# Attention groups of a transformer kernel: pieces reordered, ropes in three products, the mask added by VectorE, the remainder's P times V products stacked

### Which function is being tuned?

```python
# x (4, 256, 256); context (4, 1601, 256); 16 heads in 4 groups that share keys; head size 128
q = rms_norm((x @ wq).reshape(B, L, 16, 128), q_norm_w)
k = rms_norm((x @ wk).reshape(B, L, 4, 128), k_norm_w)
v = (x @ wv).reshape(B, L, 4, 128)
k_ctx = rms_norm((h_ctx_kv @ wk_ctx).reshape(B, T, 4, 128), k_norm_w)
v_ctx = (h_ctx_kv @ wv_ctx).reshape(B, T, 4, 128)
q = q * cos + rotate_half(q) * sin
k = k * cos + rotate_half(k) * sin
k_full = repeat(concatenate([k_ctx, k], axis=1), 4, axis=2)
v_full = repeat(concatenate([v_ctx, v], axis=1), 4, axis=2)
scores = einsum('blhd,bmhd->bhlm', q, k_full) / sqrt(128) + mask    # causal on the own keys
out = softmax(scores) @ v_full
x = x + out.reshape(B, L, 2048) @ wo
```

### What does the change do?

- The mask on the diagonal tile of the own keys was a fourth kind of matmul into the last bank of scores. It is now added by DVE, in one instruction that also takes the maximum of those 128 columns; a second reduction takes the other columns of the bank.
- Of the remainder's three products (high P with high V, high P with low V, low P with high V), 65 rows each, two are left: the free 63 rows under the high halves hold a copy of the first 63 of high P against low V, and the other 2 rows go under the low halves. POOL makes the copies of P with two more instructions per unit, SP moves the rows of V with three small DMAs per group.
- The pieces come in another order (own keys and remainder last), and the tables of jobs and of POOL's work are new. Two pieces are made two groups ahead, where it was one.
- A rope's two half products that went to POOL or DVE one by one are one instruction.

```diff
@@ -65,34 +65,38 @@
...
-PIECES = ["q0", "q1", "self", "rem"] + [("ctx", i) for i in range((CT - 1) // 2)]
+PIECES = ["q0", "q1"] + [("ctx", i) for i in range((CT - 1) // 2)] + ["self", "rem"]
 NP = len(PIECES)
 STAGES = 4
-KQ_STEPS = 5
-JOBS_AT = [[("out", 0), ("out", 1), ("piece", 1)],
-           [("piece", 2), ("piece", 3), ("piece", 4)],
-           [("piece", 5), ("q", 0), ("piece", 6)],
-           [("piece", 7), ("piece", 8)],
-           [("piece", 9), ("kq", 5), ("kq", 4)],
-           [("kq", 1), ("kq", 2), ("kq", 3), ("q", 1)],
-           [("out", 2), ("out", 3)],
-           [("piece", 0)]]
+KQ = [1, 2, 3, 4, 5]
+JOBS_AT = [[("out", 0), ("out", 1), ("piece", 2), ("q", 0)],
+           [("piece", 3), ("piece", 4)],
+           [("piece", 5), ("kq", 1), ("piece", 6)],
+           [("piece", 7), ("kq", 2), ("out", 2)],
+           [("piece", 8), ("kq", 3), ("piece", 9), ("q", 1)],
+           [("piece", 0), ("kq", 4), ("kq", 5)],
+           [("piece", 1)],
+           [("out", 3)]]
 JOB_LIST = [j for jobs in JOBS_AT for j in jobs]
 RING = [j for j in JOB_LIST if j[0] != "q"]
-PREP_SCALES = [(0,), (1,), (2,), (3,), (4, 5), (6, 7), (8, 9)]
-PREP_JOBS = [("piece", 0)] + [j for j in JOB_LIST if j[0] != "out"]
+SCALES = [(0,), (1,), (2, 3), (4, 5), (6, 7), (8, 9)]
+assert [sum({"q0": REP, "q1": REP, "self": LT, "rem": 1}.get(PIECES[p], 2) for p in ps) for ps in SCALES[:-1]] == 5 * [REP]
+NEXT = [("piece", 0), ("piece", 1)]
+PREP_JOBS = [("piece", 0), ("piece", 1), ("piece", 2), ("piece", 3), ("piece", 4), ("q", 0), ("piece", 5), ("kq", 1),
+             ("piece", 6), ("piece", 7), ("kq", 2), ("piece", 8), ("piece", 9), ("kq", 3), ("q", 1), ("kq", 4), ("kq", 5)] + NEXT
+PREP_NORM = {("piece", 2): [(0,)], ("piece", 3): ["q00", "q01", (1,)], ("piece", 4): [(2, 3)], ("piece", 6): ["q10", (4, 5)],
+             ("piece", 7): ["q11"], ("piece", 8): [(6, 7)], ("kq", 3): [(8, 9), "k"]}
...
 TERNARY_AT = {1: 0, 2: 1, 3: 2}
-KQ_AT = {s: [j for j in PREP_JOBS if j[0] == "kq"].index(("kq", s)) for s in range(1, KQ_STEPS + 1)}
 KV_PIECES = [p for p in range(NP) if PIECES[p] not in ("q0", "q1")]
-POOL_ORDER = [0, "q00", "q01", 1, "q10", "q11", 2, "k", 3, 4, 5, 6, 7, 8, 9]
-POOL_AT = [["q00", "q01"], [(1,), "q10"], ["q11", (2, 3)], ["k", (4, 5)], [(6, 7), (8, 9)], [], [], [(0,)]]
-ROPES = [e for e in POOL_ORDER if isinstance(e, str)]
+POOL_AT = [["q10", "q11"], [(2, 3)], [(4, 5)], [(6, 7)], [(8, 9), "k"], [(0,)], ["q00", "q01"], [(1,)]]
+POOL_AHEAD = 5
+ROPES = ["q00", "q01", "q10", "q11", "k"]
 ROPE_AFTER = {r: PIECES.index(p) + 1 for r, p in (("k", "self"), ("q0", "q0"), ("q1", "q1"))}
...
@@ -184,7 +191,7 @@
...
-    return [(t, P) for t in range(SELF)] + [(SELF + j, P) for j in reversed(range(lt + 1))] + [(REM, CREM)]
+    return list(range(SELF)) + [SELF + j for j in reversed(range(lt + 1))]
...
@@ -558,7 +575,7 @@
...
                 return g - 1
-            return g + 2 if job == ("piece", 0) else g + 1
+            return g + 2 if job in NEXT else g + 1
...
@@ -1243,12 +1263,24 @@
...
                 sp.wait_ge(p_hi_made, n + 1)
-                sp.wait_ge(pool_hi, n + 1)
+                sp.wait_ge(pool_hi, 2 * n + 2)
                 wait(sp, pv_done, n - 1)
...
                 sp.wait_ge(p_lo_made, 2 * n + 2)
-                sp.wait_ge(pool_lo, n + 1)
+                sp.wait_ge(pool_lo, 2 * n + 2)
                 sp.dma_start_transpose(pT_l[:, slot, 0:w, :], pl[:, slot, 0:w * P]).then_inc(turned_lo[slot], 16)
+            def stack_low(g):
+                par = g % 2
+                sp.wait_ge(vs_lo, v_done(PIECES.index("rem"), g))
+                sp.dma_start(v_h[CREM:P, par, REM, 0:DH], v_l[0:SPARE, par, REM, 0:DH]).then_inc(rem_moved, 16)
+                sp.dma_start(v_l[CREM:STACK, par, REM, 0:DH], v_l[SPARE:CREM, par, REM, 0:DH]).then_inc(rem_moved, 16)
+            def stack_high(g):
+                par = g % 2
+                sp.wait_ge(rem_moved, 48 * g + 32)
+                sp.dma_start(v_l[0:CREM, par, REM, :], v_h[0:CREM, par, REM, :]).then_inc(rem_moved, 16)
...
@@ -1259,8 +1291,12 @@
...
                     turn(g, u)
-                    if u in (3, 6) and not last:
-                        turn_queries(u // 3 - 1, g + 1)
+                    if u in (1, 6) and not last:
+                        turn_queries(u // 6, g + 1)
+                    if u == 6 and not last:
+                        stack_low(g + 1)
+                    if u == 7 and not last:
+                        stack_high(g + 1)
                     if g == 0 and u == 1:
...
@@ -1489,9 +1527,7 @@
...
                 last = three(o, (qT_h[:, par, qs, :], qT_l[:, par, qs, :]),
-                             (kT_h[:, par, k0:k0 + n], kT_l[:, par, k0:k0 + n]), True, c < CHUNKS - 1)
-                if c == CHUNKS - 1:
-                    last = mm(o[:, 0:P], identb[:, :], mask[:, :], start=False, stop=True)
+                             (kT_h[:, par, k0:k0 + n], kT_l[:, par, k0:k0 + n]), True, True)
                 last.then_inc(qk_done, 1)
...
@@ -1500,15 +1536,19 @@
...
                     pe.wait_ge(vs_lo, v_done(NP - 1, g))
+                    pe.wait_ge(rem_moved, 48 * (g + 1))
                 wait(pe, o_done, n)
-                for t, (v, rows) in enumerate(tiles):
-                    mm(PS[:, OB, 0:DH + 1], pT_h[0:rows, slot, t, :], v_h[0:rows, par, v, :], start=t == 0, stop=False)
-                    mm(PS[:, OB, 0:DH], pT_h[0:rows, slot, t, :], v_l[0:rows, par, v, :], start=False, stop=False)
+                for t, v in enumerate(tiles):
+                    mm(PS[:, OB, 0:DH + 1], pT_h[:, slot, t, :], v_h[:, par, v, :], start=t == 0, stop=False)
+                    mm(PS[:, OB, 0:DH], pT_h[:, slot, t, :], v_l[:, par, v, 0:DH], start=False, stop=False)
+                t = len(tiles)
+                mm(PS[:, OB, 0:DH + 1], pT_h[:, slot, t, :], v_h[:, par, REM, :], start=False, stop=False)
                 pe.wait_ge(turned_lo[slot], 16 * (n // 2) + 16)
-                for t, (v, rows) in enumerate(tiles):
-                    last = mm(PS[:, OB, 0:DH + 1], pT_l[0:rows, slot, t, :], v_h[0:rows, par, v, :],
-                              start=False, stop=t == len(tiles) - 1)
-                last.then_inc(pv_done, 1)
+                for t, v in enumerate(tiles):
+                    mm(PS[:, OB, 0:DH + 1], pT_l[:, slot, t, :], v_h[:, par, v, :], start=False, stop=False)
+                t = len(tiles)
+                mm(PS[:, OB, 0:DH + 1], pT_l[0:STACK, slot, t, :], v_l[0:STACK, par, REM, :], start=False, stop=True)\
+                    .then_inc(pv_done, 1)
...
@@ -1875,9 +1917,11 @@
...
                     rows = CREM if PIECES[p] == "rem" else P
+                    if p == KV_PIECES[0]:
+                        wait(dve, rem_moved, 48 * g)
                     dve.wait_ge(vs_hi, v_done(p, g))
                     v = PS[0:rows, bank, 0:n * 2 * DH].rearrange("p (t d) -> p t d", d=2 * DH)[:, :, DH:]
-                    dve.scalar_tensor_tensor(v_l[0:rows, par, t:t + n, :], v, 1 / WS, v_h[0:rows, par, t:t + n, 0:DH],
+                    dve.scalar_tensor_tensor(v_l[0:rows, par, t:t + n, 0:DH], v, 1 / WS, v_h[0:rows, par, t:t + n, 0:DH],
                                              ALU.mult, ALU.subtract).then_inc(vs_lo, 1)
...
@@ -1895,12 +1939,18 @@
...
                 dve.wait_ge(qk_done, unit_no(g, u) * CHUNKS + c + 1)
-                dve.reduce_max(mx[:, c:c + 1], PS[:, c, 0:cols(u % LT, c)], AX_X).then_inc(mx_part, 1)
+                w = cols(u % LT, c)
+                if c < CHUNKS - 1:
+                    dve.reduce_max(mx[:, c:c + 1], PS[:, c, 0:w], AX_X).then_inc(mx_part, 1)
+                    return
+                dve.tensor_tensor_reduce(PS[:, c, 0:P], PS[:, c, 0:P], mask[:, :], 1.0, -3e38, ALU.add, ALU.max,
+                                         accum_out=mx[:, c:c + 1]).then_inc(mx_part, 1)
+                dve.reduce_max(mx[:, CHUNKS:CHUNKS + 1], PS[:, c, P:w], AX_X).then_inc(mx_part, 1)
...
                 n = unit_no(g, u)
-                dve.wait_ge(mx_part, n * CHUNKS + CHUNKS)
+                dve.wait_ge(mx_part, (n + 1) * (CHUNKS + 1))
                 dve.reduce_max(mr[:, :], mx[:, :], AX_X).then_inc(mx_all, 1)
...
@@ -2115,31 +2156,26 @@
...
-            def pieces(ps, g, first=False):
-                p, n = ps[0], sum(piece_slots(q) for q in ps)
-                at = squares_at(p)
+            def scales(ps, g):
+                at = SCALES.index(ps) * REP
+                r = rs[:, at:at + REP]
                 pool.wait_ge(pc_copy, pieces_done(ps[-1], g))
-                wait(pool, pc_norm, g * NP + p)
-                step(pool.tensor_tensor(rs[:, 0:n], ss[:, at:at + n], eps_rms[:, 0:n], ALU.add))
-                last = pool.tensor_tensor(rs[:, 0:n], rs[:, 0:n], mhalf[:, 0:n], ALU.pow)
-                if first:
-                    last.then_inc(rs_made, 1)
-                    return
-                step(last)
```

(95 more changed lines are left out.)

1 line of the change is left out of this document (added).

### What does the profiler show before the change?

The page is one execution under the profiler, slowest core; times in us unless marked ns, Lnnn a source line. Parts: engine busy times, 40 slices in busy tenths (PEclk is TensorE's granted clock), DMA queues, the critical chain, the costliest instruction groups (busy, mean ns, idle before and its releaser), DMA issues.

```text
span 1245.9 us, 30134 instructions
## 1 busy us (share of the span) xinstructions
PE 1151.2 (92%) x11339; PEld 884.8 (71%) x11339; DVE 1015.7 (82%) x1950; ACT 816.6 (66%) x1897; POOL 839.9 (67%) x1004
## 2 busy tenths in 40 slices
PE   4988799999999999999999999999999986668898
PEld 3876477877778787777777777778778665336556
DVE  6676788988898888988888989889888887996752
ACT  4665577777767777777777777777777644347441
POOL 4984587786969596876869696877869532761132
PEclk9989899999999999999999999999999999889899
DMA  9990568877987869698779878677787998241053
GB/s 270 282 208 26 119 149 170 155 157 169 188 171 160 164 140 170 153 198 177 148 164 156 170 142 177 140 162 153 156 171 150 185 186 247 43 73 22 1 85 85
DMA packets 603889, 188.19 MB, mean 151 GB/s; under 512 B 581312, under 2 KB 596816, under 8 KB 603488
## 3 DMA queue, kind: packets, MB, share of 16 engines
q1 hardware_dynamic: 602720, 182.85, 70.9%
q0 software_dynamic: 1024, 3.42, 1.0%
HBM read 32.72 MB, written 8.26 MB: 33 GB/s over the span
## 4 chain that ended last, share of the span: by engine, by line
POOL 38%; PE 32%; DVE 15%; issue 5%; DMA 4%; ACT 3%; SPq 2%; POOLq 0%; DVEq 0%; ACTq 0%
PE PS L1337 6%; PE PS L1339 6%; PE PS L1338 6%; POOL rs L2124 5%; POOL rot L2138 5%; POOL ph L2151 4%; DVE mx L1898 4%; POOL kr L2130 4%; POOL rs L2123 3%; POOL pl L2154 3%; POOL qr L2143 3%; PE PS L1509 3%; POOL rot L2142 3%; PE PS L1505 2%; PE PS L1506 2%
## 5 line engine op out<-in xcount | busy, mean ns | idle before, releaser
L1898 DVE TENSOR_REDUCE mx<-PS 128x1 f32<-128x512 f32 (+2 forms) x512 | 294.2, 619 | 103.8 <-PE PS L1339 103.4
L1505 PE MATMUL PS<-v_h,pT_h 128*128 128x129 f16 (+1 forms) x1856 | 224.8, 221 | 0.9 <-ACT o_s L1587 0.8
L1506 PE MATMUL PS<-v_l,pT_h 128*128 128x128 f16 (+1 forms) x1856 | 224.7, 220 | 0.0
L2151 POOL CAST ph<-pr_end 128x705 f16<-128x705 f32 (+1 forms) x128 | 113.4, 886 | 144.5 <-ACT pr_end L1683 144.5
L1918 DVE TENSOR_TENSOR pl<-pr,ph 128x1024 f16<-128x1024 f32 x128 | 192.1, 1501 | 0.0
L1337 PE MATMUL PS<-kT_h,qT_h 128*128 128x512 f16 (+2 forms) x512 | 181.6, 355 | 7.6 <-ACT pr L1683 6.3
L1505 PEld LDWEIGHTS PS<-v_h,pT_h 128*128 128x128 f16 (+1 forms) x1856 | 182.3, 98 | 4.2 <-DMA pT_h<-ph 0.9
L1506 PEld LDWEIGHTS PS<-v_l,pT_h 128*128 128x128 f16 (+1 forms) x1856 | 182.4, 98 | 2.5
L1339 PE MATMUL PS<-kT_h,qT_l 128*128 128x512 f16 (+2 forms) x512 | 180.8, 353 | 0.0
L1338 PE MATMUL PS<-kT_l,qT_h 128*128 128x512 f16 (+2 forms) x512 | 180.8, 353 | 0.0
L1683 ACT ACTIVATE pr<-PS,nb 128x1024 f32<-128x1024 f32 x128 | 143.8, 1123 | 54.7 <-DVE nb L1906 54.7
(11 more groups left out here) (291 smaller groups left out, 2907.5 us busy)
## 6 DMA issues: line engine op xcount, KB each, us to landing
stage<-in_ctxT SPq DMA_DIRECT2D x8, 800.5 KB, 8.2
weights_kept<-relay SPq DMA_DIRECT2D x30, 128.0 KB, 2.3
ctx_kept<-ctx SPq DMA_DIRECT2D x4, 800.5 KB, 10.7
ctx<-ctx_kept SPq DMA_DIRECT2D x8, 400.2 KB, 4.2
relay<-in_w_lanes SPq DMA_DIRECT2D x14, 204.9 KB, 3.6
stage<-in_wq SPq DMA_DIRECT2D x4, 512.0 KB, 4.8
relay<-in_wo SPq DMA_DIRECT2D x4, 512.0 KB, 4.2
pT_h<-ph SPq DMA_TRANSPOSE x128, 3.8
```

Source lines behind the costliest of these rows:

```text
L1505: mm(PS[:, OB, 0:DH + 1], pT_h[0:rows, slot, t, :], v_h[0:rows, par, v, :], start=t == 0, stop=False)
L1506: mm(PS[:, OB, 0:DH], pT_h[0:rows, slot, t, :], v_l[0:rows, par, v, :], start=False, stop=False)
L1898: dve.reduce_max(mx[:, c:c + 1], PS[:, c, 0:cols(u % LT, c)], AX_X).then_inc(mx_part, 1)
L2151: pool.tensor_copy(ph[:, slot, HALF:LAST + w], pr_end[:, 0:BANK + w]).then_inc(pool_hi, 1)
```

### How fast was the old version?

| | |
|---|---|
| time, median of 3 runs | 1248.82 us (1246.52 to 1251.42) |
| profiled execution | 1247.73 us, span 1245.9 us |
| PE busy | 1151.2 us (92%), 11339 matmuls |
| DVE busy | 1015.7 us (82%), 1950 instructions |
| ACT busy | 816.6 us (66%) |
| POOL busy | 839.9 us (67%), 1004 instructions |
| DMA queue of SP | 70.9% of 16 engines |
| from 185 to 1010 us: PE, DVE, ACT, POOL | 813.8, 711.9, 597.5, 625.3 us of 825 |

### Did it help?

Change in run time: +3.1%.

The changed kernel takes 1288.01 us (1286.34 to 1290.65, 4 runs) beside 1250.12 us of the kernel before in the same measurement: a ratio of 1.0308, 95% interval 1.0276 to 1.034. It was forecast at 1238 us. One of the four executions of the kernel without POOL's copies took 1510.6 us at a mean clock of 0.75, a slower state of the chip, and is left out of its median.

What follows compares the result with a forecast made beforehand. The prediction took TensorE (PE) to bound the kernel in the groups, busy for 99.24 of 100 us. From 1248.8 us it took 14 for matmuls saved and added 3 for waiting: 1238 us, range 1224 to 1255.

Steps and rivals of the forecast that it cites:

- POOL's copies: In the groups, two short copies added to POOL per unit, taken as free while they end no wait of PE.
- The step that failed outright: In the groups, work added to DVE and POOL was taken as free as long as it ends no wait of PE.
- The saving: Two matmuls fewer per unit, 0.12 us per unit; with some 120 of 128 units bound by PE, about 14 us.
- its term: DVE's second pass over the last bank: an estimated 0.2 us per unit, 3 us in 100, DVE staying below PE.
- The three products of a query's rope: On POOL, the three products of a rope were said to cost what the four did.
- The weak spot of the new order: Own keys made in unit 4, wanted rotated by PE in unit 5: a short wait, about 3 us over the groups.
- The strongest way to the other side: PE waits for the rotated own keys 2 us in each of 15 groups, 30 us against 14, giving 1265 us.

### Why was the prediction wrong?

The forecast was 1238 us, from 14 us of matmuls saved and 3 us of waiting added; measured were 1288 us.

**The main cause**, in the groups, is that PE stood waiting for P, which DMAs transpose, and these transposes had become slower. The sum had one term for waiting, 3 us for the rotated keys, and none for transposed P, since it read the change as instructions and not as a memory layout. The change dropped a small tile and enlarged others, and so the four tiles of the transposes of P moved from multiples of 256 bytes to 128 bytes beside one. The DMA engines then moved some 215 GB/s in a transpose instead of 290, its shortest time rose from 3.4 to 4.0 us, the DMA queue was busy for 969 us instead of 883, and PE waited 30.1 us for transposed P over 13 to 14 groups where it had waited 0.8. With an unused tile of 128 bytes as the only edit the changed kernel took 1264.4 us instead of 1288.0, and its 15 groups 857.2 us instead of 882.3, beside 855.9 in the kernel before. The Trainium skill, in "DMA: Bandwidth & Descriptors", section "How a descriptor splits into AXI transactions", says that a read begins at a multiple of 256 bytes and that a descriptor which starts elsewhere fetches bytes that it does not use. The slower transposes agree in direction; whether the source or the destination does it, no run here tells. The same page, under "DMA Transpose (X-bar)", asks for 32-byte alignment; all of these tiles had that, and the transposes were slower all the same.

**The step that failed outright** was "what is added to DVE and POOL is free as long as it ends no wait of PE", in which SP was left out. The change adds three small DMAs per group to SP's queue, 2.3 us of it, in units 6 and 7, where SP works without a rest for 28 us (429.59 to 457.73 us in one group). SP took its instructions one after the other, so the transposes behind them were issued 1.5 us later. Without these DMAs the kernel took 1266.5 us; with the same DMAs issued in unit 5, where SP waits anyway, 1270.1. So they cost about as much as the addresses do, and the 18 and the 24 us cannot be added up: both make the same transposes late, and either edit alone brings most of the groups' loss back (15 groups take 882.3 us as changed, 857.2 with the addresses put back, 861.0 without the small DMAs and 867.9 with them in unit 5). The new order of the pieces takes part, too: with the old order and all else as changed, slow transposes included, the kernel took 1261.3 us, 14 us less ahead of the groups and 14 us less in them. Shorter transposes seem to empty the queue sooner, too: with the addresses put back, those of high P in units 7 and 0 were issued 5.16 and 5.34 us after the exponentials, where it had been 5.66 and 6.45. What the addresses cost once the small DMAs are gone was not run.

**The saving** was sized about right per unit and did not reach the time. Two matmuls of 0.06 us each left every unit, 0.96 us per group; without PE's gaps, 13 groups took 720.0 us (763.2 - 43.2) where it had been 730.5 (737.7 - 7.2), which is 0.81 us per group. That it would leave the time was wrong, since new waits took its place. With the old order of the pieces and without the small DMAs, but with the slow transposes, the kernel has the saving and takes 1248.0 us against 1249.1: PE's gaps grew by 17 us in 13 groups, most of them for transposed P. With the order and the small DMAs as changed and the addresses put back, PE's gaps in 13 groups are 20.9 us where they had been 7.2, and its waits for rotated keys (8.7 us, before 3.4) and for transposed P (7.2 us, before 0.8) make up 11.7 of these 13.7 us. That is as much as 13 groups save in matmuls: 12.5 us by the forecast, 10.2 measured in the same way. PE's being busy for 99% of a stretch showed that it was the slowest, not by how much. The old order without small DMAs and with the addresses of before was not run, so it is open how much of the 14 us could be had.

**DVE** was harmless, as forecast, and its term was set too high: a unit takes 0.08 us more of it against 0.2 forecast, as the two passes overlap, and none of PE's waits in the groups ends on it. **POOL's** copies cost nothing that shows: without them the kernel took 1289.8 us. The three products of a query's rope last 3.0 us in sum, as the four did.

**The weak spot of the new order** was named rightly and sized nearly so. PE waits for the rotated own keys in every group, 0.65 us each time, 8.4 us in 13, where it had waited 3.4 us for keys before. The forecast had 3 us for the difference, measured are 5. The chain on POOL was read rightly, six instructions and 5.9 us. What the forecast missed is the other end of it: POOL scales and rotates these keys in one go before it turns to the next unit's P. POOL's timeline in the changed kernel:

```profile
420.61 0.20 POOL L2163 TENSOR_TENSOR rs<-ss,eps_rms 128x4 f32<-128x4 f32 x1 [3.58 <-ACT kr L1627]
420.89 2.07 POOL L2164 TENSOR_TENSOR rs<-rs,mhalf 128x4 f32<-128x4 f32 x1
423.11 1.12 POOL L2169 TENSOR_TENSOR kr<-kr,rs 128x384 f32<-128x384 f32 x1
424.30 0.74 POOL L2176 TENSOR_TENSOR rot<-kr,tab 128x256 f32<-128x256 f32 x1
424.99 0.73 POOL L2178 TENSOR_TENSOR rot<-kr,tab 128x256 f32<-128x256 f32 x1
425.80 0.72 POOL L2179 TENSOR_TENSOR kr<-rot 128x256 f32<-128x256 f32 x1
426.47 0.78 POOL L2188 CAST ph<-pr_end 128x705 f16<-128x705 f32 x1
```

POOL waits 3.58 us for ScalarE's copy of the last piece, works on it for 5.9 us, and casts P at 426.47 us, though the exponentials were done at 422.95. In the mean of 12 groups this cast comes 3.5 us after the exponentials in this unit, and 3.9, 2.3 and 1.9 us in the three units after the next, where it had been 3.0, 0.1, 0.1 and 1.1; in units 3 to 5 it comes earlier than before, at 0.1 us instead of 0.8 to 1.4.

**Ahead of the groups** the prediction saw nothing, and 12 of the 38 us lie there. The keys' transposes stood between the pieces, and each waited for a chain of ScalarE, POOL and DVE that scales the keys just made, 9 us in four waits. With the transposes behind all pieces the first unit ended at 151.0 us instead of 159.3, where it had been 147.2 before; the other 4 us were not traced. That kernel's time was nevertheless 1287.4 us, and most of the gain was given back in two of its groups, so the 12 us are where the time is spent and are not shown to be what it would save. With the addresses put back, the start is nearly all that is left: of the 14 us that this kernel is slower than the one before, 11 lie ahead of the groups.

The strongest way to the other side was given as 1265 us by waits for the rotated keys alone. The side was right, and the cause and the size were not: these waits grew by 5 us.

### What carries over to other kernels?

When a change drops, adds or resizes a tile, work out which tiles behind it move, and look at the addresses of those that DMA transposes read and write: compare the shortest landing time of the same transpose before and after, which was 3.9 to 4.0 us here in nine kernels whose queues differed, and 3.4 in the two with the old addresses. Count an instruction that is added to the engine that issues the DMAs as work on the path, by the stretch in which that queue has no rest, and put it where the queue waits. An engine that is busy for 99% tells nothing of the second limit; look for how long its inputs lie ready before it takes them, and enter a saving in full only up to that slack.

### What was not expected of the hardware?

- A transpose of 14 or 15 tiles of P took at least 3.4 us with its tiles at multiples of 256 bytes, and 3.9 to 4.0 us at 64 or 128 bytes beside one; it made no difference which of the two. No other offsets were run.
- A gap of 2.3 us of PE can be followed by a stretch at half its clock, and need not be. In the run with the keys' transposes moved, matmuls of 512 columns start 0.21 us apart up to 1004.99 us and 0.43 us apart from 1005.34 us on (PE's timeline: start us, us), which is the lower of the two levels, 1.2 instead of 2.4 GHz; the granted clock has a mean of 0.83 from 1005 to 1015 us. In the changed kernel a gap of 2.3 us at the same place was not followed by it: the granted clock is 1.00 from 1000 to 1015 us.

```profile
1004.47 0.25 PE L1486 MATMUL PS<-ident,kr 65*128 65x65 f32 x1 [2.13 <-POOL kr L2169]
1004.56 0.38 PE L1375 MATMUL PS<-kT_h,qT_h 128*128 128x512 f16 x1
...
1005.34 0.63 PE L1375 MATMUL PS<-kT_h,qT_h 128*128 128x512 f16 x1
1005.76 0.63 PE L1376 MATMUL PS<-kT_l,qT_h 128*128 128x512 f16 x1
```
